# Norm and quantisation of the last feed-forward's input, placed among the last pair of heads

## The diff under test

Norm and quantisation of each tile go into the list of the attention, behind the output projection of that tile: N (statistics on VectorE, Ln, Exp, bias and the normed tile on ScalarE), Z (maximum, reciprocal and rounding on VectorE, scaling back to bf16 on GpSimd), Q (transposes into the banks of the projection, copy by ScalarE). In pair 7 GpSimd scales the probabilities, and ScalarE writes the attention's output with its bias, both VectorE's before. Part of the first weight (12 of 32 chunks, now stored chunk by chunk) is loaded during the attention, the rest at the start of the feed-forward; `q1T` and `t1` become tensors of the whole program. Core of the diff (engine by engine; what is left out are the placements, the old helper functions and the old loops of the feed-forward, which all go):

```diff
+    done = list(range(1, NT)) + [0]
+    def finish(k):
+        if k >= 1:
+            out.append(("Z", k - 1, done[k - 1]))
+        out.extend([("W", done[k], 0), ("W", done[k], 1)])
+        if k >= 2:
+            out.append(("Q", k - 2, done[k - 2]))
+        out.append(("N", k, done[k]))
...
         elif i < len(items) and m >= 5:
-            out += [("W", m - 4, 0), ("W", m - 4, 1)]
-    out += [("W", ti, n2) for ti in (13, 14, 15, 0) for n2 in range(2)]
-    return out
+            finish(m - 5)
+    for k in range(12, NT):
+        finish(k)
+    return out + [("Q", 14, done[14]), ("Z", 15, done[15]), ("Q", 15, done[15])]
...
             @blk.gpsimd
...
+                for it in order:
+                    if it[0] == "X" and it[1] == 7:
+                        m = it[2]
+                        g.wait_ge(s_rr, m + 1)
+                        if m < 16:
+                            for u in range(1 if m == 0 else 0, 2):
+                                lo = 64 if u == 0 else 0
+                                g.tensor_scalar(pp[:, m % 2, u, lo:lo + 192], pp[:, m % 2, u, lo:lo + 192],
+                                                rr[:, m % 2, 0, u:u + 1], None, ALU.mult)
+                                x = g.tensor_scalar(pp[:, m % 2, u, 256:384], pp[:, m % 2, u, 256:384],
+                                                    rr[:, m % 2, 1, u:u + 1], None, ALU.mult)
+                        else:
+                            x = g.tensor_scalar(pr_[:, :], pr_[:, :], rr[:, 2, 0, 0:1], None, ALU.mult)
+                        x.then_inc(s_p7, 1)
+                    elif it[0] == "Z":
+                        _, k, ti = it
+                        g.wait_ge(s_qz, k + 1)
+                        if k >= 2:
+                            g.wait_ge(N.tp, k - 1)
+                        g.tensor_scalar(q1c[:, k % 2, :], lx[k % 2].bitcast(I32)[:, :], am[:, ti:ti + 1],
+                                        1.0 / 127.0, ALU.mult, ALU.mult).then_inc(N.ap, 1)
...
             @blk.sync
+                sp.wait_ge(s_av, use(4, 0))
+                sp.dma_start(t1[:, 0:12, :, :], t_d[0, :, 0:12288].rearrange("p (c j d) -> p c j d", c=12, j=ND)
+                             ).then_inc(l_t1[0], 16)
...
             @blk.tensor
+                    elif it[0] == "Q":
+                        _, k, ti = it
+                        n = banked[it]
+                        pj_out(t, n - 2)
+                        norm_pe_transpose(t, N, q1c, ident, as_tiles(pj[:, n % 2, :]), k)
...
             @blk.scalar
+                    elif it[0] == "V" and it[1] == 7:
+                        _, pr, m = it
+                        b = use(pr, m)
+                        c0 = 64 if m == 0 else 0
+                        s.wait_ge(s_av, b + 1)
+                        s.activation(yT[:, pr, 128 * m + c0:128 * (m + 1)], tb[:, b % 2, 384 + c0:512],
+                                     AF.Identity, bias=bia[:, 3, pr:pr + 1]).then_inc(s_y7, 1)
+                    elif it[0] == "N":
+                        _, k, ti = it
+                        norm_act_rstd(s, N, k, ti, 1)
+                        s.drain()
+                        s.activation(nb[:, ti:ti + 1], N.rstd[:, ti:ti + 1], AF.Copy, scale=neg[:, ti:ti + 1])
+                        s.drain()
+                        if k >= 2:
+                            s.wait_ge(N.ap, k - 1)
+                        s.activation(lx[k % 2][:, :], xs[:, ti, :], AF.Identity, scale=N.rstd[:, ti:ti + 1],
+                                     bias=nb[:, ti:ti + 1]).then_inc(s_xh, 1)
+                    elif it[0] == "Q":
+                        _, k, ti = it
+                        norm_act_evac(s, N, q1T, as_tiles(pj[:, banked[it] % 2, :]), k, ti)
...
             @blk.vector
+                    elif it[0] == "X" and it[1] == 7:
+                        _, pr, m = it
+                        v.wait_ge(s_x, item(pr, m) + 1)
+                        if 2 <= m < 16:
+                            v.wait_ge(s_p7, m - 1)
...
+                            v.reciprocal(rr[:, m % 2, :, u0:2], den[:, m % 2, :, u0:2]).then_inc(s_rr, 1)
...
+                    elif it[0] == "N":
+                        _, k, ti = it
+                        v.drain()
+                        for hf in range(2):
+                            v.bn_stats(N.st6[:, k % 2, hf, :], xs[:, ti, 512 * hf:512 * (hf + 1)])
+                        v.drain()
+                        v.bn_aggr(N.mv[:, ti, :], N.st6[:, k % 2, :, :].rearrange("p a b -> p (a b)"))
+                        v.drain()
+                        v.tensor_scalar(neg[:, ti:ti + 1], N.mv[:, ti, 0:1], -1.0, None,
+                                        ALU.mult).then_inc(N.st, 1)
+                    elif it[0] == "Z":
+                        _, k, ti = it
+                        v.wait_ge(s_xh, k + 1)
+                        v.tensor_reduce(am[:, ti:ti + 1], lx[k % 2][:, :], AX.X, ALU.max,
+                                        apply_absolute_value=True)
+                        v.drain()
+                        v.tensor_scalar(am[:, ti:ti + 1], am[:, ti:ti + 1], 1e-5, None, ALU.max)
+                        v.drain()
+                        v.reciprocal(ra[:, ti:ti + 1], am[:, ti:ti + 1])
+                        v.drain()
+                        v.tensor_scalar(lx[k % 2].bitcast(I32)[:, :], lx[k % 2][:, :], ra[:, ti:ti + 1], 127.0,
+                                        ALU.mult, ALU.mult).then_inc(s_qz, 1)
```

More of the change, by code:

```diff
@@ L92, in as_tiles @@
     return bank.bitcast(BF16).rearrange("p (j c) -> p j c", j=ND)
[L96 to L140, removed]
 A0_PIECES = 17
@@ L808, in a1_order, with emit_l1attn @@
         elif i < len(items) and m >= 5:
-            out += [("W", m - 4, 0), ("W", m - 4, 1)]
-    out += [("W", ti, n2) for ti in (13, 14, 15, 0) for n2 in range(2)]
-    return out
-def emit_l1attn(nc, p, xs, lnT, ident, wqk, wqk_d, w_qk, wv, wv_d, w_v, wo_d, bias_d, bo_d):
+            finish(m - 5)
+    for k in range(12, NT):
+        finish(k)
+    return out + [("Q", 14, done[14]), ("Z", 15, done[15]), ("Q", 15, done[15])]
+def emit_l1attn(nc, p, xs, lnT, ident, wqk, wqk_d, w_qk, wv, wv_d, w_v, wo_d, bias_d, bo_d,
+                q1T, t1, t_d, l_t1):
     order = a1_order()
@@ L817, in emit_l1attn @@
     for it in order:
-        if it[0] in ("P", "W") or it[0] == "A" and it[2] == 0:
+        if it[0] in "PWQ" or it[0] == "A" and it[2] == 0:
             banked[it] = len(banked)
@@ L824, in emit_l1attn @@
     users = [it for _, it in users]
-    on_act = [it[0] == "P" and it[1] == "q" for it in users]
-    freed = [(a, sum(x == a for x in on_act[:n + 1])) for n, a in enumerate(on_act)]
+    by = ["n" if it[0] == "Q" else "q" if it[:2] == ("P", "q") else "p" for it in users]
+    freed = [(x, by[:n + 1].count(x)) for n, x in enumerate(by)]
     n_pre = 24
@@ L860, in emit_l1attn @@
         pr_ = place(nc, p + "pr", 136, [128, T], BF16)
+        lx = [place(nc, p + f"lx{i}", 120 - 8 * i, [128, D], F32) for i in range(2)]
+        q1c = place(nc, p + "q1c", 12, [128, 2, D], BF16)
+        neg = sb("neg", [128, NT], F32)
+        nb = sb("nb", [128, NT], F32)
+        am = sb("am", [128, NT], F32)
+        ra = sb("ra", [128, NT], F32)
         bo = sb("bor", [1, D], BF16)
@@ L871, in emit_l1attn @@
         tq = tb.bitcast(BF16)
+        N = norm_state(nc, es, p + "n")
+        s_rr, s_p7, s_y7, s_xh, s_qz = sem("rr"), sem("p7"), sem("y7"), sem("xh"), sem("qz")
         cst, s_bia, s_bo, s_b2 = sem("cst"), sem("bia"), sem("bo"), sem("b2")
@@ L879, in pj_out, with y_done @@
         def pj_out(e, n):
-            on_scalar, cnt = freed[n]
-            e.wait_ge(s_qe if on_scalar else s_pe, cnt)
+            x, cnt = freed[n]
+            e.wait_ge({"p": s_pe, "q": s_qe, "n": N.ev}[x], cnt)
+        def y_done(e, pr, m):
+            e.wait_ge(s_y7 if pr == 7 else s_y, m + 1 if pr == 7 else 16 * pr + m + 1)
         with nc.Block() as blk:
@@ L887, in _ @@
                 g.memset(one[:, :], 1.0)
+                g.memset(N.rstd[:, NT:NT + 1], LN_EPS)
                 g.memset(pp[:, :, 0, 0:64], 0.0)
@@ L977, in _ @@
                         b = use(pr, m, k)
-                        t.wait_ge(s_p, item(pr, m) + 1)
+                        if pr == 7:
+                            t.wait_ge(s_p7, m + 1)
+                        else:
+                            t.wait_ge(s_p, item(pr, m) + 1)
                         if b >= 2:
@@ L981, in _ @@
                             if mb < 16:
-                                t.wait_ge(s_y, 16 * pb + mb + 1)
+                                y_done(t, pb, mb)
                             else:
@@ L1043, in _ @@
                         pj_out(t, n - 2)
-                        t.wait_ge(s_y, 16 * 7 + ti + 1)
+                        y_done(t, 7, ti)
                         if ti == 0:
@@ L1144, in _ @@
                                         negate=True).then_inc(s_mx, 1)
```

(56 more changed lines are left out.)

## What the kernel has to compute

```python
def _layernorm(x, axis=-1, eps=1e-5):
    m = jnp.mean(x, axis=axis, keepdims=True)
    v = jnp.var(x, axis=axis, keepdims=True)
    return (x - m) / jnp.sqrt(v + eps)

def act_quant(x):
    scale = 127.0 / jnp.clip(jnp.max(jnp.abs(x), axis=-1, keepdims=True), 1e-05)
    return jnp.clip(jnp.round(x * scale), -128, 127) / scale

def bit_linear(x, w):   # weight_quant: ternary weights
    ...
    return jnp.einsum('bsd,hd->bsh', xq, wq)

x = x + _L1_attn_ref(_layernorm(x), ...)      # local blocks of 64, two global ones; ctx @ Wo.T + bo
h = bit_linear(_layernorm(x), w1)             # 1024 -> 4096
h = _silu(depthwise_conv1d(h, conv_w, conv_b))
x = x + bit_linear(h, w2)                     # 4096 -> 1024
```

## Where the time went without the edit

| what | value |
|---|---|
| time, median of 3 runs | 2296.45 us (2292.74 to 2488.86) |
| profiled execution: own time; span of the slowest core, 5 | 2293.34 us; 2291.8 us |
| granted TensorE clock, mean of the span, 8 cores | 0.904 to 0.908 |
| busy share of the span: TensorE, VectorE, ScalarE, GpSimd | 85%, 51%, 48%, 1% |
| busy TensorE and granted clock, 1670 to 1700 us | 30.0 of 30 us, 1.00 |
| busy TensorE and granted clock, 1760 to 1805 us | 14.7 of 45 us, 0.50 |
| granted clock, 1805 to 1830 us | 0.86 |
| small operations of the norm: merged statistics, Ln, Exp, reciprocal | 209, 302, 206, 178 ns |
| eight transposes of one tile, at clock 0.50 | 1.01 us |

### Its profile

How to read it: one execution, slowest core, us unless ns; L and a number is a source line. 1 busy time by engine, 2 the same in 40 slices (tenths; PEclk the granted TensorE clock), 3 DMA queues, 4 the chain that set the end, 5 groups by cost and what they waited for, 6 DMA issues and landing times. The chain is left out here.

```text
span 2291.8 us, 35064 instructions; the slowest of 8 cores (2278.8 to 2291.8 us)
## 1 busy us (share of the span) xinstructions
PE 1955.2 (85%) x12314; PEld 911.1 (40%) x12314; DVE 1167.9 (51%) x2092; ACT 1101.0 (48%) x1994; POOL 28.7 (1%) x72
## 2 busy tenths in 40 slices
PE   3699999887899995999988888777893699979999
PEld 1334333323344442444444444444441344434444
DVE  2322656424535521521646666666556588875442
ACT  2477676754411100111225777677544788864221
POOL 0000000000000000000000000000000000000000
PEclk8799999868899997999999999788796699989999
DMA  7101545500087604622001000000101222241332
GB/s 191 30 1 38 168 162 169 119 2 1 1 212 225 215 28 83 203 63 46 1 1 29 11 11 11 11 11 2 38 1 75 83 74 74 74 136 57 111 118 85
DMA packets 64746, 170.12 MB, mean 74 GB/s; under 512 B 4416, under 2 KB 37184, under 8 KB 57664
## 3 DMA queue, kind: packets, MB, share of 16 engines
q1 hardware_dynamic: 58208, 134.31, 17.2%
q0 software_dynamic: 6368, 33.56, 8.4%
HBM read 167.85 MB, written 33.55 MB: 88 GB/s over the span
## 5 line engine op out<-in xcount | busy, mean ns | idle before, releaser
L671 PE MATMUL f0R<-lnT,wgu 128*128 128x512 bf16 x1536 | 336.0, 382 | 26.6 <-DMA wgu<-f0wgu_d 26.6
L431 ACT ACTIVATE a0bq<-a0S 128x1024 bf16<-128x1024 f32 (+1 forms) x320 | 268.8, 894 | 117.2 <-PE a0S L355 116.6
L671 PEld LDWEIGHTS f0R<-lnT,wgu 128*128 128x128 bf16 x1536 | 151.3, 99 | 210.9 <-issue 32.6
L706 ACT ACTIVATE f0si<-f0R 128x1024 bf16<-128x1024 f32 x48 | 49.2, 1025 | 386.6 <-PE f0R L671 386.6
L1305 PE MATMUL g1hp<-g1q1T,g1t 128*128 128x512 bf16 x1024 | 225.6, 381 | 5.4 <-DVE g1a L1425 4.0
L1329 PE MATMUL g1hp<-g1t,g1q1T 128*128 128x512 fp8e4 x1024 | 222.7, 381 | 2.1 <-ACT g1q1T L1380 2.1
L732 DVE TENSOR_TENSOR f0hT<-f0si,f0R 128x1024 bf16<-128x1024 bf16 x48 | 58.6, 1222 | 225.2 <-PE f0R L671 225.2
L1102 ACT ACTIVATE a1pt<-a1T 128x768 bf16<-128x768 bf16 (+2 forms) x152 | 118.6, 787 | 113.2 <-PE a1T L987 103.6
L372 PE MATMUL a0y<-a0bq,a0vv 128*64 128x512 bf16 (+3 forms) x640 | 128.4, 396 | 28.1 <-DVE a0yT L511 18.3
L1305 PEld LDWEIGHTS g1hp<-g1q1T,g1t 128*128 128x128 fp8e4 x1024 | 98.4, 98 | 132.4 <-issue 19.6
L1329 PEld LDWEIGHTS g1hp<-g1t,g1q1T 128*128 128x128 bf16 x1024 | 100.5, 98 | 124.1 <-issue 4.4
(11 more groups left out here) (189 smaller groups left out, 2947.9 us busy)
## 6 DMA issues: line engine op xcount, KB each, us to landing
a0wst<-g1w_d SPq DMA_DIRECT2D x64, 512.0 KB, 4.1
f0wst<-g1w_d SPq DMA_DIRECT2D x32, 1024.0 KB, 5.9
hs_scr<-g1hsp SPq DMA_DIRECT2D x32, 512.0 KB, 3.2
g1q1T<-hs_scr SPq DMA_DIRECT2D x8, 2048.0 KB, 9.1
wgu<-f0wgu_d POOLq DMA_DIRECT2D x24, 512.0 KB, 6.6
xs<-x SPq DMA_DIRECT2D x8, 1024.0 KB, 11.9
t_scr<-f0wt SPq DMA_DIRECT2D x32, 256.0 KB, 3.3
g1t<-t_scr SPq DMA_DIRECT2D x2, 4096.0 KB, 12.7
```

What stands on the lines that cost most here:

```text
L431: s.activation(bq[:, u % 4, :, n0:512], sS[:, u % 2, :, n0:512], AF.Square).then_inc(s_sq, 1)
L671: mm = t.matmul(R[:, k % 4, 512 * n2:512 * (n2 + 1)], wgu[:, cc % 3, x, j, :], lnT[:, j, t0 + 512 * n2:t0 + 512 * (n2 + 1)], start=(j == 0 ...
```

## Measured

| | before | after |
|---|---|---|
| time, median | 2296.45 us (7 runs, lowest 2292.74) | 2285.54 us (7 runs, lowest 2283.94) |
| profiled execution, span of the slowest core | 2291.8 us | 2284.0 us |
| granted TensorE clock, mean of the span, 8 cores | 0.904 to 0.908 | 0.908 to 0.914 |

The account below looks back on a forecast made before the run. The prediction took a VectorE-ScalarE circle of 8.2 us a round as the bound: 131 us for sixteen rounds plus 9 is 140 against 165, a gain of 25, less 10, leaving 15: 2281 us, range 2262 to 2302.

Parts of the forecast that it names:

- the 74 us that stood alone: Norm and quantisation between the projection's last matmul and the feed-forward's first; the change was to remove nearly all of it.
- The circle and its length: Projection rounds: VectorE's statistics, ScalarE's norm, then VectorE's maximum, through two in-order queues, set the pace at 8.2 us a round.
- TensorE would no longer set the pace: In a round TensorE has 5.7 us of old work and some 0.5 us of transposes, below the round's 8.2 us.
- Sixteen equal rounds: Output projection with norm inside: sixteen rounds of 8.2 us each, 131 us.
- the measured 91 us: Output projection before the change, first to last matmul: 16 tiles at 5.7 us a tile.
- The 9 us behind the last statistics: After the last round: norm, maximum, GpSimd's scaling, transposes and copy, about 9 us before the feed-forward.
- The 10 us taken off: Deducted from the 25 us gain: waiting TensorE's lower clock (0.82 when 56 us busy in 75) and GpSimd's scaling of the probabilities.
- 25 us from first W to feed-forward: First output projection matmul to the feed-forward's first: 140 us against 165 before, a gain of 25.
- The forecast gain of 15 us: Whole kernel: the gain of 25 us less 10, leaving 15 us, 0.7%.
- The slower side: TensorE at half clock in the rounds: 11.5 us each, 184 us and 9 behind, 2324 us; slower by over 2% 0.06.

## Afterwards

### Why the prediction was right, and which of its terms were off

**The main cause.** The kernel gained 9 us and not the 74 us that stood alone, because the norm now runs in a circle of two in-order queues: VectorE and ScalarE each work through a list in its order. VectorE takes statistics of a tile, ScalarE norms it, and VectorE's next work, but for two score maxima and a reciprocal, is that tile's maximum, for which it waits 1.59 us. The round is the circle's length, 8.11 us, where TensorE needed 5.43 before. Letting VectorE take the maximum one round later, with the rounding and transposes that hang on it, and changing nothing else, made the rounds in which VectorE waits for nothing 6.46 us, the stretch of the output projection (W) 116.4 us for 135.9, and the kernel 2264.17 us for 2285.54. So of the 2.7 us that a round grew, 1.6 are the wait; the other 1.0 is VectorE's own work, now longer than TensorE's. The last two rounds, in which no attention is left, show it with the least beside it: they too take 8.11 us, with 2.50 us of waiting, and 5.56 us with the maximum one round later.

The Trainium skill, page "Perfetto Trace Analysis", section "Optimization Strategy", says that the same gap repeating on an engine can mean too few buffers. The repeating gap is here, 1.53 to 1.59 us in ten rounds and 2.50 in the last four on core 5, but the normed tiles had two buffers both with the gap and without it: it was the order.

**The circle and its length.** The forecast of 8.2 us a round, put together from the durations of the operations in their new order, was right: 8.11 measured. That TensorE would no longer set the pace was right too: where its clock was granted at 0.50 for 3.4 us, the round was still 8.12 us.

**Sixteen equal rounds.** This is the term that was mis-sized: 16 x 8.2 = 131 us from the first W to the last statistics, where core 5 took 141.2 (1648.7 to 1789.9). The sum gave every tile 8.2 us. The round in which the attention of the first block's global query rows ends is no such round: from 1742.88 to 1760.89 us, 18.0 us, 9.9 more than the others. The timeline of core 5 shows it:

```profile
1742.88 1.27 DVE L1224 TENSOR_TENSOR xs<-a1pj,xs 128x512 f32<-128x512 f32 x2
...
1746.32 5.44 POOL L888 TENSOR_SCALAR a1pr<-a1pr,a1rr 128x2048 bf16<-128x2048 bf16 x1 [1.80 <-DVE a1rr L1183]
...
1752.01 0.80 PE L997 MATMUL a1T<-ident,a1pr 128*128 128x128 bf16 x6 [6.96 <-POOL a1pr L888]
...
1756.86 0.43 PE L1039 MATMUL a1pj<-a1pt,a1vv 128*64 128x64 bf16 x8 [0.25 <-ACT a1pt L1111]
...
1757.39 0.28 DVE L1218 TENSOR_SCALAR a1yT<-a1pj,a1bia 128x64 bf16<-128x64 f32 x1 [11.24 <-PE a1pj L1039]
1757.59 1.21 DVE L1239 TENSOR_REDUCE a1am<-a1lx 128x1 f32<-128x1024 f32 x1
...
1760.89 0.69 DVE L1224 TENSOR_TENSOR xs<-a1pj,xs 128x512 f32<-128x512 f32 x1 [0.79 <-PE a1pj L1054]
```

Everything else waits there for a chain: GpSimd's 5.44 us of scaling (VectorE took 0.75 us for the same operation before), then three turns of transposes, copies and matmuls, then VectorE's addition of the bias, after 11.24 us of idle time. VectorE's queue holds the next tile's maximum behind that last operation. In the mean of the cores this round is 18.3 us; with VectorE doing the scaling it was 15.8, with the output written by VectorE as well 14.4: part of the excess is the exchange; that the rest is the fixed order is read from the trace and was not tried. With the maximum one round later it was 18.6. Before the change the round was long too, 11.9 us on core 5 for 5.43, but it was in the measured 91 us already, and so was overlooked in the new sum.

**The 9 us behind the last statistics**, for the last tile's norm, maximum, scaling, transposes and copy, were right: on core 5 the last statistics end at 1789.9 us and the feed-forward's first matmul starts at 1799.0.

**The 10 us taken off.** The forecast took 10 of the 25 us off for a lower clock of a waiting TensorE and for GpSimd's slower scaling. The first reason was wrong: the clock in the rounds was granted at 0.92, not 0.82, and TensorE's time doesn't matter there, since at full clock it waits 2.08 us a round for VectorE's addition. What did cost is the exchange of engines: 4.4 us between the pair's last Q or K projection and the first W (22.2 us for 17.8). Of this 2.0 went when VectorE scaled the probabilities again, and the other 2.5 when it wrote the output too; without both, the time from that last projection to the feed-forward is 166.4 us against 173.2, and the kernel took 2276.32 us. It bought nothing in the rounds, since VectorE has 1.59 us of waiting in each and the two pieces fit in. A small part came after: the feed-forward's first half takes 231.2 us for 229.3. Its start runs at a granted clock of 0.76 (1799 to 1810 us) where it was 0.86 (1808.8 to 1820), its first 64 matmuls take 16.6 us for 15.5, and ScalarE loads its table, 1.28 us, in front of the first copy, where it did so behind the second copy before. That these two make up the 1.9 us was read from the traces and not tried by itself.

**The account.** The forecast was 25 us from first W to feed-forward. Measured there, in the mean of the cores, it is 164.3 less 151.1, so 13 us, the difference being mainly the long round, with some 1.5 us each in the first round and the one behind the long one. Less 4.4 in front and 1.9 behind, 7 us are left; the timed runs say 9, between 6 and 13 by the interval. The forecast gain of 15 us is on the right side and too large: 2281 us forecast, 2285.54 measured. That it came so near is partly luck. The size of the 10 us taken off was not worked out from any row, and it took up more than half of the 18 us that were really lost, some 10 of them in a round that the sum did not know.

**The slower side.** The forecast's way to a slower kernel, 2324 us by TensorE at half its clock in the rounds, did not come: over the rounds of core 5 the granted clock was 0.92.

### What to carry to other kernels

When work moves into a stage that another engine bounds, don't compare busy sums. Follow the order of every in-order queue and look for a producer on one engine whose consumer is the next entry of the engine that fed it; that circle's length is the pace, and one round of distance between producer and consumer removes it (here 6.46 us for 8.11). An engine that waits in such a circle has free time: here work taken off it to other engines saved nothing in the rounds and lengthened the stretches outside them. And a sum of equal rounds has to be checked for the round that isn't equal.

### What the runs showed of the hardware

GpSimd's elementwise multiplication in bf16 is far slower than VectorE's: 762 ns against 268 for 128x192, 616 against 249 for 128x128, 5437 against 753 for 128x2048. From int32 to bf16 it took 1117 ns for 128x1024, as fast as ScalarE's 1146 before. The Trainium skill, page "GPSIMD Engine Reference", section "4.1 Engine selection", calls operations of one input there roughly line-rate; the bf16 rows of this case do not agree, with 7.2 times VectorE's duration at 128x2048, and the int32 row is nearer.

In the kernel with the maximum one round later, the second 128x192 scaling took 1159 to 1161 ns in place of 762 in ten rounds of core 0, each time beside VectorE's rounding of 128x1024, which began some 0.16 us later and took 0.80 us for 0.76. GpSimd's operation was held up and VectorE's hardly. GpSimd's timeline there, on core 0:

```profile
1698.35 0.76 POOL L884 TENSOR_SCALAR a1pp<-a1pp,a1rr 128x192 bf16<-128x192 bf16 x1 [2.35 <-DVE a1rr L1182]
1699.09 0.60 POOL L886 TENSOR_SCALAR a1pp<-a1pp,a1rr 128x128 bf16<-128x128 bf16 x1
1699.67 1.16 POOL L884 TENSOR_SCALAR a1pp<-a1pp,a1rr 128x192 bf16<-128x192 bf16 x1
1700.81 0.60 POOL L886 TENSOR_SCALAR a1pp<-a1pp,a1rr 128x128 bf16<-128x128 bf16 x1
```

In the kernel after the change, where VectorE waits while GpSimd scales, no 128x192 scaling on core 5 took over 765 ns; on cores 1 and 2 one took 1.28 and 1.26 us, with that rounding inside it. Spans on GpSimd are rough, so this is an observation and not a rule.
